# A new time table for a software-pipelined audio tower: when TensorE runs its score heads and its shifted-score heads

**Profile.** How to read it: one execution, slowest core, us unless ns; L and a number is a source line. 1 busy time by engine, 2 the same in 40 slices (tenths; PEclk the granted TensorE clock), 3 DMA queues, 4 the chain that set the end, 5 groups by cost and what they waited for, 6 DMA issues and landing times. The chain is left out here.

```text
span 3692.1 us, 62219 instructions
## 1 busy us (share of the span) xinstructions
PE 3470.5 (94%) x22896; PEld 2556.2 (69%) x22896; DVE 2191.4 (59%) x5467; ACT 1587.5 (43%) x3268; POOL 267.8 (7%) x459
## 2 busy tenths in 40 slices
PE   4799999999999999999999999999999999999986
PEld 3567777667777776777777677777767777667754
DVE  2366655566655666666566666566666655666542
ACT  0244344443344544444454434445444444443432
POOL 0000000000000000000000000000000000000000
PEclk8789999999999999999999999999999999899986
DMA  2223332223323323333332233233233322223330
GB/s 87 33 43 76 79 72 59 64 45 79 79 62 67 71 63 57 79 79 70 68 67 62 52 79 79 63 67 71 63 57 79 79 62 67 55 56 78 76 63 27
DMA packets 209859, 243.09 MB, mean 66 GB/s; under 512 B 23234, under 2 KB 191766, under 8 KB 209176
## 3 DMA queue, kind: packets, MB, share of 16 engines
q1 hardware_dynamic: 209560, 239.12, 30.1%
HBM read 78.94 MB, written 8.26 MB: 24 GB/s over the span
## 5 line engine op out<-in xcount | busy, mean ns | idle before, releaser
L1105 DVE TENSOR_REDUCE row_max<-score 126x2 f32<-126x504 f32 x1536 | 992.3, 679 | 303.9 <-PE score L687 297.9
L896 ACT ACTIVATE room<-prob 126x504 f32<-126x504 f32 x1536 | 848.4, 593 | 489.7 <-PE prob L711 468.6
L687 PE MATMUL score<-kT,qT 48*126 48x252 f32 x3072 | 614.8, 342 | 59.7 <-DVE row_max L1105 26.4
L711 PE MATMUL prob<-qT,kT 50*126 50x252 f32 x3072 | 604.5, 343 | 52.0 <-ACT room L896 33.4
L687 PEld LDWEIGHTS score<-kT,qT 48*126 48x126 f32 x3072 | 406.0, 202 | 244.8 <-DVE row_max L1105 154.9
L711 PEld LDWEIGHTS prob<-qT,kT 50*126 50x126 f32 x3072 | 387.4, 201 | 254.6 <-ACT room L896 151.8
L1091 DVE SCALAR_TENSOR_TENSOR k_lo<-back,qk_bias,k_hi 128x252 fp32r<-128x252 f32 x128 | 55.5, 475 | 383.1 <-ACT k_hi L865 198.7
L726 PE MATMUL back<-room,vaug 126*32 126x252 f32 x3584 | 274.0, 439 | 0.0
L616 PE MATMUL front<-values,gelT 128*126 128x256 f32 x1024 | 236.4, 379 | 0.0
L1227 POOL TENSOR_SCALAR var<-mv 126x2 f32<-126x2 f32 x192 | 53.9, 281 | 2322.8 <-DVE mv L945 2322.8
L616 PEld LDWEIGHTS front<-values,gelT 128*126 128x126 f32 x1024 | 190.1, 188 | 26.3
(11 more groups left out here) (185 smaller groups left out, 4941.5 us busy)
## 6 DMA issues: line engine op xcount, KB each, us to landing
experts<-in_fw SPq DMA_DIRECT2D x128, 512.0 KB, 4.8
kT<-k_hi SPq DMA_DIRECT2D x384, 126.0 KB, 3.7
qT<-q_hi SPq DMA_DIRECT2D x384, 126.0 KB, 3.8
kT<-k_lo SPq DMA_DIRECT2D x192, 126.0 KB, 3.8
qT<-q_lo SPq DMA_DIRECT2D x192, 126.0 KB, 4.0
out<-hf SPq DMA_DIRECT2D x32, 252.0 KB
xs<-in_x SPq DMA_DIRECT2D x32, 128.0 KB, 2.2
qT<-maxT SPq DMA_DIRECT2D x192, 15.8 KB
```

The costliest lines, as they stand in the source:

```text
L687: last = pe.matmul(score_bank[n % 2][0:TT, tt * TP:(tt + 1) * TP], qT[i][r:r + CORE, p, tt * TT:(tt + 1) * TT], kT[i][r:r + CORE, p, :], s ...
L711: last = pe.matmul(prob_bank[n % 2][0:TT, tt * TP:(tt + 1) * TP], kT[i][r:r + CORE + 2, p, tt * TT:(tt + 1) * TT], qT[i][r:r + CORE + 2, p ...
L896: act.activation(probs[:, n % RING, :, :], prob_bank[n % 2][0:TT, 0:2 * TP].rearrange("p (k t) -> p k t", k=2), ACT.Exp, scale=SCALE[st]). ...
L1105: dve.tensor_reduce(row_max[SET_N[c, st] % 2][:, :, h], score_bank[n % 2][0:TT, 0:2 * TP] .rearrange("p (t k) -> p t k", t=2), AX.X, ALU.m ...
```

**Starting point.**

| what | value |
| --- | --- |
| median of the timed runs | 3724.54 us |
| the profiled execution's own time, and its span | 3693.82 us, 3692.1 us |
| mean granted clock of TensorE | 0.937 of full speed |
| TensorE (PE) busy | 3470.5 us, 94% |
| VectorE (DVE) busy | 2191.4 us, 59% |
| ScalarE (ACT) busy | 1587.5 us, 43% |
| PE busy between 1500 and 2202 us (six clips) | 681.5 of 702.0 us |

**Task.**

```python
h = _L0_tok_ref(x, ...)                                   # 5-frame convolution, relu, batch norm
h = h + _L0_attn_ref(_layernorm(h), keys, values)         # 1024 parameter tokens, gelu
h = h + _L0_ffn_ref(_layernorm(h), w_route, compress, routed)   # top 2 of 8, rank 16
h = h + _L1_attn_ref(_layernorm(h), Wq, Wk, Wv)           # set 0
h = h + _L1_ffn_ref(_layernorm(h), ...)                   # sets 1, 2, then 2 of 8 experts

# one set of heads:
scores = einsum('bhtk,bhsk->bhts', q, kk) / scale
attn = softmax(scores, axis=-1)
ctx = einsum('bhts,bhsk->bthk', attn, v)
```

**Patch.** PERIOD goes from 1250 to 1204 ticks and every stage gets a new tick; the stages, their code, their waits and their buffers are the same. FRONT assigns the fills to the front and back banks anew. The old table has runs such as eleven score and shifted-score heads one after the other on TensorE. The new one mostly places two score heads and two shifted-score heads together and puts other stages between them.

```diff
-PERIOD = 1250
+PERIOD = 1204
 PLAN = """
...
-    score_out.2.9@3992 weigh_out.1.1@4003 score_out.2.10@4005 attend_out.1.12@4006 score.2.6@4010
...
+    score.1.2@3478 score.1.3@3479 score_out.1.3@3495 score.1.4@3497 score.1.5@3498 score_out.1.4@3507
...
-FRONT = {"a2", "a3", "av", "c01", "c10", "c20", "c21", "cT1", "conv", "ffn", "gz", "h01", "h10", "k0", "lg0", "lg1",
-         "mx1", "n1T", "n4T", "n5T", "o03", "o10", "o20", "o22", "o23", "q0", "q2", "rc", "sp", "v0", "v1",
-         "wo1", "y0"}
+FRONT = {"a2", "a3", "av", "c00", "cT0", "cT1", "conv", "h00", "h10", "k0", "k1", "k2", "lg0", "lg1", "mx0", "mx2",
+         "o03", "o11", "o20", "o21", "o23", "rc", "sp", "v0", "v1", "v2", "wo0", "y0", "y1"}
```

More of the change, by code:

```diff
@@ new lines @@
+    x_load@0 x_columns_out@1108 x_columns@1189 conv.0@1209 conv.1@1243 batch_norm@1261 norm_token.1@1416
+    rows_token.1@1424 n1@1510 gram@1604 gram_out@1632 diagonals@1709 n1_out@1723 spread@1783 spread_out@1840
+    keys.0@1941 keys.1@1956 keys.2@1957 keys.3@1967 token_values.0.0@1974 token_values.0.1@2019
+    token_values.1.0@2035 token_values.1.1@2043 token_values_out@2061 keys_out.0@2075 keys_out.1@2076
+    norm_token.2@2081 n2@2090 keys_out.2@2099 keys_out.3@2100 n2_out@2143 rows_token.2@2189 route_out@2204
@@ new lines @@
+    route@2221 gates@2256 gap_exp@2309 ceg_columns_out@2313 ceg_columns@2329 ffn_out@2369 norm_token.3@2410 ffn@2411
+    rows_token.3@2450 n3@2455 n3_out@2458 lok.0@2472 hik.0@2501 k.0@2508 hiq.0@2522 loq.0@2522 q.0@2563 v.0.0@2668
+    score.0.0@2683 score.0.1@2683 score.0.2@2685 v.0.1@2686 score.0.3@2687 score.0.4@2688 score.0.5@2706
+    score.0.6@2707 score_out.0.0@2716 score_out.0.1@2716 score_out.0.2@2717 score_out.0.3@2722 score.0.7@2726
+    score.0.8@2736 score.0.9@2751 score.0.10@2752 score_out.0.4@2756 score_out.0.5@2757 score_out.0.6@2761
@@ new lines @@
+    score_out.0.7@2765 score_out.0.8@2766 place_k.0@2771 place_q.0@2775 score.0.11@2783 score.0.12@2796
+    score.0.13@2801 score.0.14@2805 score_out.0.9@2814 score_out.0.10@2814 score_out.0.11@2815 score_out.0.12@2817
+    score_out.0.13@2828 score_out.0.14@2831 score.0.15@2847 score_out.0.15@2849 v_out.0@2859 max_columns.0@2880
+    max_split.0@2886 attend.0.0@2924 attend.0.1@2925 attend.0.2@2944 attend.0.3@2945 max_columns_out.0@2964
+    attend.0.4@2980 attend.0.5@2981 attend_out.0.0@3001 attend_out.0.1@3001 attend_out.0.2@3004 attend_out.0.3@3021
@@ new lines @@
+    attend.0.6@3030 attend.0.7@3031 attend_out.0.4@3043 attend_out.0.5@3044 attend_out.0.6@3057 attend_out.0.7@3059
+    attend_out.0.8@3068 weigh.0.0@3080 attend.0.8@3081 attend.0.9@3081 attend.0.10@3081 attend.0.11@3082
+    weigh.0.1@3083 attend.0.12@3084 attend.0.13@3085 weigh.0.2@3091 context_out.0.0@3092 attend.0.14@3093
+    attend.0.15@3094 attend_out.0.9@3095 context_out.0.1@3095 place_max.0@3098 weigh.0.3@3104 weigh_out.0.0@3104
+    context.0.0@3113 attend_out.0.10@3117 attend_out.0.11@3118 context.0.1@3122 norm_mix.4@3133 weigh_out.0.1@3137
@@ new lines @@
+    attend_out.0.12@3138 attend_out.0.13@3147 attend_out.0.14@3156 attend_out.0.15@3186 rows_mix.4@3207
+    norm_mix.5@3212 weigh_out.0.2@3212 weigh_out.0.3@3214 n4@3219 rows_mix.5@3223 k.1@3228 lok.1@3248 q.1@3256
+    loq.1@3286 n4_out@3308 q.2@3315 hik.1@3324 hiq.1@3328 loq.2@3408 score_out.1.0@3415 lok.2@3419 k.2@3433
+    score.1.0@3434 place_k.1@3447 score_out.1.1@3448 hiq.2@3451 score.1.1@3460 score_out.1.2@3462 hik.2@3475
+    score.1.2@3478 score.1.3@3479 score_out.1.3@3495 score.1.4@3497 score.1.5@3498 score_out.1.4@3507
@@ new lines @@
+    score_out.1.5@3508 v_out.1@3516 mean0@3520 score_out.1.6@3538 score_out.1.7@3539 score.1.6@3546
+    score_out.1.8@3546 score.1.7@3547 score_out.1.9@3551 score_out.1.10@3554 v.1.0@3558 v.1.1@3559
+    score_out.1.11@3571 place_q.1@3577 logits_out0@3584 score_out.1.12@3585 score_out.1.13@3590 score.1.8@3594
+    score.1.9@3595 place_q.2@3603 logits.0@3606 score.1.10@3610 score.1.11@3614 score.1.12@3616 score.1.13@3616
+    score.1.14@3617 score.1.15@3618 score_out.1.14@3618 score_out.1.15@3630 max_split.1@3655 score.2.0@3656
@@ new lines @@
+    score.2.1@3657 max_columns.1@3660 logits_exp.0@3661 score_out.2.0@3664 score_out.2.1@3665 score_out.2.2@3666
+    score_out.2.3@3671 score_out.2.4@3687 score_out.2.5@3688 score_out.2.6@3692 score.2.2@3696 place_k.2@3703
+    max_columns_out.1@3704 score_out.2.7@3704 attend_out.1.0@3705 attend_out.1.1@3705 score_out.2.8@3709
+    score.2.3@3718 mix_weights@3719 score_out.2.9@3732 score_out.2.10@3734 score.2.4@3735 score_out.2.11@3748
+    score_out.2.12@3749 score.2.5@3776 attend.1.0@3777 attend.1.1@3782 score.2.6@3783 attend_out.1.2@3793
@@ new lines @@
+    attend_out.1.3@3795 attend_out.1.4@3796 score.2.7@3811 attend.1.2@3813 score.2.8@3814 attend.1.3@3815 v.2.0@3818
+    attend_out.1.5@3819 attend.1.4@3824 attend.1.5@3825 score.2.9@3825 score.2.10@3826 score_out.2.13@3830
+    v.2.1@3830 score_out.2.14@3831 score.2.11@3832 attend.1.6@3833 attend.1.7@3833 score.2.12@3834 weigh.1.0@3835
+    score.2.13@3836 attend.1.8@3837 attend.1.9@3837 score.2.14@3838 weigh.1.1@3838 attend.1.10@3841 attend.1.11@3842
+    score.2.15@3842 attend_out.1.6@3844 attend_out.1.7@3845 score_out.2.15@3846 max_split.2@3848 bias_rows@3873
@@ new lines @@
+    weigh.1.2@3873 max_columns.2@3877 attend.1.12@3885 attend.1.13@3886 context.1.0@3887 attend.1.14@3888
+    attend.1.15@3888 attend.2.0@3893 attend.2.1@3894 attend_out.1.8@3894 weigh.1.3@3895 attend.2.2@3909
+    attend.2.3@3912 place_max.1@3915 context_out.1.0@3923 attend.2.4@3931 attend.2.5@3933 attend_out.1.9@3936
+    context.1.1@3942 v_out.2@3946 attend_out.1.10@3952 attend.2.6@3954 attend.2.7@3957 weigh.2.0@3973
+    attend_out.1.11@3979 weigh_out.1.0@3981 attend.2.8@3986 attend.2.9@4001 weigh.2.1@4001 attend.2.10@4002
@@ new lines @@
+    attend.2.11@4004 weigh_out.1.1@4004 max_columns_out.2@4011 attend_out.1.12@4015 attend_out.1.13@4017
+    attend_out.1.14@4018 attend_out.1.15@4019 context_out.1.1@4027 place_max.2@4048 attend.2.12@4050
+    attend.2.13@4051 weigh_out.1.2@4054 attend_out.2.0@4056 attend_out.2.1@4057 attend_out.2.2@4057
+    attend_out.2.3@4057 weigh_out.1.3@4058 weigh.2.2@4082 cT.0@4083 attend.2.14@4090 attend.2.15@4091
+    context.2.0@4096 wo.0@4106 context_out.2.0@4112 weigh.2.3@4112 attend_out.2.4@4116 attend_out.2.5@4129
@@ new lines @@
+    attend_out.2.6@4130 attend_out.2.7@4138 attend_out.2.8@4138 attend_out.2.9@4139 attend_out.2.10@4140
+    context.2.1@4142 attend_out.2.11@4144 weigh_out.2.0@4145 attend_out.2.12@4150 wo_out.0@4153 attend_out.2.13@4160
+    weigh_out.2.1@4165 cT_out.0@4166 cT.1@4173 attend_out.2.14@4180 attend_out.2.15@4193 context_out.2.1@4193
+    weigh_out.2.2@4197 weigh_out.2.3@4202 wo_out.1@4213 wo.1@4231 cT_out.1@4239 norm_last@4262 rows_last@4263
+    mean1@4272 n5@4303 logits_out1@4322 logits.1@4345 experts_load@4376 experts_chosen@4402 n5_out@4417
@@ L111 @@
+    residual@4428 logits_exp.1@4466 hidden.0.0@4469 hidden.1.0@4479 hidden.0.1@4511 hidden_out.0.0@4532
+    hidden_out.1.0@4540 hidden.1.1@4550 hidden_out.0.1@4569 hidden_out.1.1@4653 expert_sum.0.0@4678
+    expert_sum.0.1@4680 expert_sum.1.0@4684 expert_sum_out.0@4701 expert_sum.1.1@4707 expert_sum_out.1@4730
+    store@5013
 """
```

**Forecast.** The prediction took TensorE to bound the kernel. Recovered waits of 83 us plus 14 us from fewer unequal runs, less a loss of 10 to 15 us, summed to about 85 us: 3640 us, range 3575 to 3695.

**Outcome.** Change in run time: -5.1%.

The new kernel takes 3529.33 us (median of four runs, 3525.30 to 3545.24) against 3718.22 us of the kernel before beside it. The ratio is 0.9494, with a 95% interval of 0.9440 to 0.9547: 5.1% or 189 us faster.

A forecast was written before the change was run, and what follows sets the result against it.

The forecast's parts named there:

- TensorE bounds the kernel: Whole kernel: TensorE is busy 94% of the span; no work is removed, so only its waits or poor pace can be won.
- an even and an odd head run side by side: Score and attend heads on TensorE: partition halves work side by side, so a run should cost 0.43 us per even-odd pair.
- fewer unequal runs: Head runs on TensorE: 51 pair times a period before and 50 after, worth 14 us.
- the long runs lose some 4 us a clip: Close-standing heads: banks not free cost some 4 us a clip; the new table recovers 2.6 us, or 83 us in 32.
- q.0, v.2 and gram now stand between the heads: New table's head runs: these full matmuls come between the heads, so VectorE and ScalarE catch up behind them; no separate size.
- a lower clock under denser matmuls: TensorE: denser matmuls lower its clock, part of a loss of 10 to 15 us shared with filling and draining.
- filling and draining: Filling and draining: the other part of the 10 to 15 us loss shared with a lower clock.
- the way to the other side: Tighter table: waits only move to bank turns and placed heads met too early; half a microsecond a clip lost, about 3740 us.

**Why the time fell by 189 us, more than the 85 us predicted.**

The new kernel took 3529 us, below the predicted range of 3575 to 3695 us.

**The main cause: TensorE's clock.** TensorE is granted one of two clocks, and half clock means the lower one, 1.2 GHz. The kernel before spends 9.0 us of each clip at half clock, at up to three places in the dense part, where heads over 48 and 50 partitions and weigh stages (exponentials times v) follow one another with waits for VectorE and ScalarE and hardly a full product. The new table puts the product v of set 2 (2.1 us, over all 128 partitions) and others between those heads, and 1.5 us a clip are left. In the profiled executions the falls cost 109.20 - 105.44 = 3.76 us a clip before and 104.82 - 103.90 = 0.92 us after (mean clip less the median clip at full clock), which over 29 clips is 82 of the 149 us between these two executions.

Two runs tell whether this is cause or company. With v of set 2 alone moved out of the heads again, the new kernel took 3688 us instead of 3529 us and the clock fell in each of the 29 clips; but the waits of TensorE that the profile names rose too, from 64 to 118 us between 200 and 3200 us, so not all of these 159 us are clock. With four full products put in v's place that nobody reads, this kernel took 3648 us: the mean clock rose from 0.944 to 0.972, the half-clock time fell from 8.0 to 1.4 us a clip, and the named waits stayed the same (118 and 117 us). Work was added, no wait was taken away, and the time fell by 40 us, so the clock is a cause.

One product in the right place is not enough. With v of set 2 alone moved among the heads of the old table, the kernel before took 3760 us instead of 3722 us. In the run of heads that got it the falls were gone (none in 29 clips, 11 before), but the clock still fell at the later runs, and in 19 clips also where v had stood. And with only the heads of the old table regrouped in twos it took 3756 us: the grouping gives nothing without products between.

The Trainium skill (TensorE: Matmul & The Clock Gate, "What's actually happening") says that the gate follows how busy TensorE has been recently. The traces agree: in the new kernel with v moved out, TensorE was busy 2.48 of 3.40 us around the start of a fall, and with the products put in its place the fall was gone. They also show falls without a long pause: one clip of before had 0.4 us as its longest named wait, TensorE was busy 109.6 of its 112.5 us, and its clock fell three times.

**The rest.** At full clock a clip takes 103.90 us instead of 105.44 us, 1.54 us or 45 us over 29 clips: in one such clip of each kernel TensorE was idle 2.6 instead of 3.3 us and busy 101.4 instead of 102.0 us. The start and the last clips give another 22 us (19 of them behind the last clip's start: 305.8 instead of 324.7 us). The granted clock rose there too, from 0.76 to 0.80 ahead of the third clip and from 0.83 to 0.85 behind the last start, so part of the 22 us is clock as well. 82, 45 and 22 us are the 149 us between the profiled executions. The timed medians are 189 us apart because the profiled execution of before was a good one, 24 us under its median, and that of after the slowest of its four, 16 us over its median. Those 40 us go with the clock: the kernel before ran in 3698 us at a mean clock of 0.935 and in 3736 us at 0.922, the new one in 3545 us at 0.969 and in 3525 us at 0.976.

**Step by step.**

- That TensorE bounds the kernel, so that only waits and poor pace can be won: half right. TensorE is the bound, but its busy time is not fixed work: it fell from 3470.5 to 3337.5 us with the same matmuls.
- That an even and an odd head run side by side, 0.43 us a pair, and that fewer unequal runs are worth 14 us: right in mechanism and about right in size; a pair takes 0.43 us in both kernels, and busy time at full clock fell by 0.6 us a clip, 18 us over 29 clips. The Trainium skill (TensorE: Matmul & The Clock Gate, "Part 3: Packing small matmuls — row/col tiling") tells of this concurrency of matmuls on different rows; the traces show starts 0.01 us apart.
- That the long runs lose some 4 us a clip to banks that are not free, of which the new table recovers 2.6 us: too large. In a full-clock clip of before TensorE is idle 3.3 us in all, and the named waits of the heads are 45.8 us between 200 and 3200 us, 1.7 us a clip. The measured gain at full clock is 1.5 us a clip, pairs included, and even maxima and exponentials over half the keys shorten such a clip by only 2.1 us. Maxima alone over half the keys gave 0.6 us, since the exponentials of 593 ns took their place.
- That q.0, v.2 and gram now stand between the heads: only v.2 is new there; the old table had q.0 and gram between heads too.
- That a lower clock under denser matmuls costs part of a loss of 10 to 15 us: the step that failed. No run shows such a loss. The term had the wrong sign and was mis-sized by far: the fuller table holds the clock up, which gave 82 us in the profiled pair and goes with some 40 more in the timed runs. The granted clock of 0.92 stood in the very window row of the dense part that the prediction read for VectorE's share, and a mean of 0.937 in the table; neither was priced.
- That filling and draining cost the rest of it: also wrong in sign. Start and end together took 22 us less, in part by a higher clock.
- That the waits only move (the way to the other side): in part true, and not at the price that it named. All waits that the profile names in the middle come to 62 us before and 64 us after (between 200 and 3200 us); one of them, of set 0's scores for their q, grew from 4.7 to 21.7 us. The time fell all the same. The new wait isn't harmless either: the falls that are left come behind it.

**What stays open.** With maxima and exponentials over half the keys, the half-clock time went from 9.0 to 4.4 us a clip with TensorE's order untouched, and unread full products in the new table took it from 8.0 to 1.4 us with the waits kept. How much is due to the narrow heads and how much to the waits between them was not separated; whether a narrow filler would have done as well as a full one was not tried; and why one clip falls and the next, with the same work, does not, is not known.

**What to carry to other kernels.**

Price the granted clock first: where the same repeated stage takes 105 and 112 us in one trace, look for the stretches at half clock and at what TensorE did just ahead of them. In this kernel a full-width product that has slack was worth most as filler among narrow, dependent matmuls. Moving one isn't free: it leaves a hole and can bring new waits elsewhere (3760 instead of 3722 us here), so the place that it leaves needs a filler of its own. A busy share of 97% says nothing about this, since at half clock a matmul is busy for about twice as long (1.83 against 0.98 us for a weigh stage).

**What the hardware showed that was not expected.**

- The clock fell without any long pause: in the kernel before, the longest named wait in a clip with three falls was 0.4 us, and the clip took 7 us more than one at full clock.
- Added work paid: 4 unread full products a clip, 128 in all, made the kernel 3648 instead of 3688 us.
- One microsecond at half clock cost 0.4 us of the clip's time in the kernel before and 0.54 us in the new one (straight lines through the 29 clips of each). That it was less than 0.5 before, because TensorE had waits in those stretches that the slower matmuls filled, is likely but not shown.
- In the new kernel, the five clips with the longest wait (1.1 us or more) for set 0's q all had a fall behind it; of the 24 others 6 had one.
